# Last pair's softmax interleaved with the first expert units, and a reordered end of the expert phase

## The edit

Only the order of steps changes, and at the very end the engine of one eviction and one signal. Pair 7's softmax, formerly all ahead of unit 0, is dealt over units 0 to 3: `max` and `exp` of half 0 ahead of unit 0, its `inv` and `mul` ahead of unit 1, half 1's `max` and `exp` ahead of unit 2, its `inv` and `mul` ahead of unit 3; `pt`, `pv` and `op` shift with them over units 3 to 7. At the end, `g` of unit 78 goes ahead of `h` of unit 79. The last `y` signals after its lower bank and again after its upper one; ScalarE evicts the lower, VectorE the upper, and VectorE's eviction stands between the additions `rows` 0,0 and `rows` 0,1.

```diff
-    between = {0: [m[0][0], m[0][1], m[1][0], m[1][1], m[0][2], m[0][3], m[1][2], m[1][3]],
-               3: [("pt", last, 0), ("pt", last, 1)], 4: [("pv", last, 0), ("pv", last, 1)], 5: [("pv", last, 2), ("pv", last, 3)],
-               6: [("op", last, 0), ("op", last, 1)], 7: [("op", last, 2), ("op", last, 3)]}
+    between = {0: [m[0][0], m[0][1]], 1: [m[0][2], m[0][3]], 2: [m[1][0], m[1][1]], 3: [m[1][2], m[1][3], ("pt", last, 0)],
+               4: [("pv", last, 0), ("pt", last, 1)], 5: [("pv", last, 1), ("pv", last, 2)], 6: [("pv", last, 3), ("op", last, 0), ("op", last, 1)],
+               7: [("op", last, 2), ("op", last, 3)]}
...
+            ahead = n == UNITS - 1
+            if ahead:
+                s.append(("g", *order[n - 1]))
             s.append(("h", k, t))
-            if n > 0:
+            if n > 0 and not ahead:
                 s.append(("g", *order[n - 1]))
...
-                s += [("fin", t)] if t == 0 else [("rows", 0, 0), ("rows", 0, 1), ("fin", t), ("rows", t, 0), ("rows", t, 1)]
+                s += [("fin", t)] if t == 0 else [("rows", 0, 0), ("fin", t), ("rows", 0, 1), ("rows", t, 0), ("rows", t, 1)]
...
+        y_lower = sem("y_lower")
...
+                    if m == 0 and (k, t) == (BLOCKS - 1, FTILES - 1):
+                        last.then_inc(y_lower, 1)
                 last.then_inc(y_done, 1)
...
             def finish(t):      # ScalarE
-                act.wait_ge(y_done, nth["y", BLOCKS - 1, t])
+                if t == FTILES - 1:
+                    act.wait_ge(y_lower, 1)
+                else:
+                    act.wait_ge(y_done, nth["y", BLOCKS - 1, t])
                 act.wait_ge(consts_ready, 1)
-                for m in range(DC if t == FTILES - 1 else 1):
-                    nc.scalar.activation(yt[:, m, t * FT:(t + 1) * FT], ps[:, Y_BANK + 2 * t + m, :], ACT.Identity, bias=sb2s[:, m:m + 1]
-                                         ).then_inc(yt_ready[t], 1)
+                nc.scalar.activation(yt[:, 0, t * FT:(t + 1) * FT], ps[:, Y_BANK + 2 * t, :], ACT.Identity, bias=sb2s[:, 0:1]
+                                     ).then_inc(yt_ready[t], 1)
...
             def finish(t):      # VectorE
-                if t == FTILES - 1:
-                    return
                 dve.wait_ge(y_done, nth["y", BLOCKS - 1, t])
```

## What the kernel has to compute

```python
xn = layernorm(x)
# 16 heads in 8 pairs: pairs 0 and 1 local windows, pairs 2 to 7 "sinkhorn" buckets
dots2 = einsum(bq, concat[bk_r, bk]) * dh ** -0.5
sink_out = einsum(softmax(dots2), concat[bv_r, bv])
attn = concat[local_out, sink_out] @ w_out + b_out
# experts: 2 shared (hidden 512), 64 routed (hidden 64, top 8), computed densely
h = silu(xn @ W1 + B1) @ W2 + B2
routed = sum over e of cw_e * h_e
out = x + attn + routed + shared
```

## Baseline

| | before |
|---|---|
| median of 3 runs | 489.21 us |
| the profiled execution's own time | 489.58 us |
| its span on the slowest core, core 6 | 488.0 us |
| spans of the eight cores | 485.6 to 488.0 us |
| TensorE busy (matmul) | 470.0 us, 96% |
| VectorE, ScalarE, GpSimd busy | 331.6, 279.9, 113.4 us |
| TensorE busy from 262 to 476 us | 213.85 of 214 us |
| granted TensorE clock, mean of core 6 | 0.989 |

### One profiled run, no edit

The page is one execution under the profiler, slowest core; times in us unless marked ns, Lnnn a source line. Parts: engine busy times, 40 slices in busy tenths (PEclk is TensorE's granted clock), DMA queues, the critical chain, the costliest instruction groups (busy, mean ns, idle before and its releaser), DMA issues.

```text
span 488.0 us, 10963 instructions; the slowest of 8 cores (485.6 to 488.0 us)
## 1 busy us (share of the span) xinstructions
PE 470.0 (96%) x3583; PEld 400.5 (82%) x3583; DVE 331.6 (68%) x602; ACT 279.9 (57%) x506; POOL 113.4 (23%) x103
## 2 busy tenths in 40 slices
PE   6789999999999999999999999999999999999995
PEld 6668888998989889898987888888788888888874
DVE  4558678897869868697662424776677767776674
ACT  2537337747577565765776455555555555555533
POOL 4046404104040040400161132222222232222200
PEclk9789999999999999999999999999999999999999
DMA  7943200101010010020030011211111111210002
GB/s 189 311 129 104 90 2 1 46 2 41 6 46 3 1 46 1 1 80 12 1 87 23 23 44 46 63 44 44 44 54 56 44 43 46 65 43 23 1 2 86
DMA packets 12726, 24.28 MB, mean 50 GB/s; under 512 B 1152, under 2 KB 5376, under 8 KB 12544
## 3 DMA queue, kind: packets, MB, share of 16 engines
q1 hardware_dynamic: 12096, 22.42, 15.5%
q10 hardware_dynamic: 576, 1.17, 1.0%
HBM read 20.44 MB, written 1.05 MB: 44 GB/s over the span
## 4 chain that ended last, share of the span: by engine, by line
PE 85%; DVE 6%; issue 3%; ACT 2%; DMA 1%; DVEq 0%; POOL 0%; ACTq 0%; POOLq 0%
PE ps L586 23%; PE ps L588 22%; PE ps L587 22%; PE ps L671 5%; PE ps L749 4%; PE ps L701 3%; PE ps L726 2%; PE ps L734 2%; DMA xb<-in_x 1%; PE ps L716 1%; DVE pr L1120 1%; DVE rmax L1118 1%; DVE stats L1030 1%; ACT qz L932 1%; PE ps L773 1%
## 5 line engine op out<-in xcount | busy, mean ns | idle before, releaser
L990 ACT ACTIVATE slots_l<-ps,consts 128x512 f32<-128x512 f32 x80 | 54.9, 688 | 94.1 <-PE ps L588 93.2
L571 POOL TENSOR_TENSOR mixed_l<-rows_x,mixed_h 128x512 fp32r<-128x512 f32 x40 | 51.7, 1295 | 171.8 <-ACT mixed_h L981 171.8
L1243 DVE TENSOR_TENSOR slots_l<-slots_l 128x512 f32<-128x512 f32 x64 | 44.3, 693 | 55.1 <-ACT slots_l L990 55.1
L1249 DVE TENSOR_TENSOR wl<-slots_l,wh 128x512 fp32r<-128x512 f32 x80 | 54.9, 686 | 30.5 <-ACT wh L1001 30.5
L586 PE MATMUL ps<-wh,mixed_h 128*128 128x512 f32 x160 | 63.1, 394 | 2.1 <-DVE wl L1249 1.9
L586 PE MATMUL ps<-xh,mixed_h 128*128 128x512 f32 x160 | 62.7, 392 | 0.0
L587 PE MATMUL ps<-wl,mixed_h 128*128 128x512 f32 x160 | 62.5, 391 | 0.0
L588 PE MATMUL ps<-wh,mixed_l 128*128 128x512 f32 x160 | 62.5, 391 | 0.0
L588 PE MATMUL ps<-xh,mixed_l 128*128 128x512 f32 x160 | 62.4, 390 | 0.0
L587 PE MATMUL ps<-xl,mixed_h 128*128 128x512 f32 x160 | 62.3, 389 | 0.0
L893 ACT ACTIVATE kv<-ps 64x256 f32<-64x256 f32 (+1 forms) x72 | 39.7, 622 | 28.0 <-PE ps L588 27.5
(11 more groups left out here) (149 smaller groups left out, 946.5 us busy)
## 6 DMA issues: line engine op xcount, KB each, us to landing
rows_x<-in_block_w SPq DMA_DIRECT2D x40, 256.0 KB, 2.6
wst<-in_pair_w SPq DMA_DIRECT2D x8, 512.0 KB, 4.1
rows_x<-slots_l SPq DMA_DIRECT2D x32, 64.0 KB
featw<-in_feat_w SPq DMA_DIRECT2D x1, 1536.0 KB, 19.0
slots_l<-in_x SPq DMA_DIRECT2D x2, 512.0 KB, 13.9
acc<-in_own SPq DMA_DIRECT2D x1, 1024.0 KB, 20.8
out<-acc SPq DMA_DIRECT2D x4, 256.0 KB, 2.4
consts<-in_consts ACTq DMA_DIRECT2D x1, 566.0 KB, 14.0
```

Of the source, the lines that this page charges most:

```text
L571: nc.gpsimd.tensor_tensor(ffn_l[:, k % SLOTS, :], stage[:, k % SLOTS, :], ffn_h[:, k % SLOTS, :].bitcast(F32), ALU.subtract).then_inc(bloc ...
L990: nc.scalar.activation(hid[:, n % 2, :], psum("h", k, t), ACT.Silu, bias=bias[:, k:k + 1]).then_inc(*free_of(("h", k, t)))
L1243: nc.vector.tensor_tensor(src, src, cwb[:, r % 2, t * FT:(t + 1) * FT], ALU.mult).then_inc(hid_scaled, 1)
L1249: nc.vector.tensor_tensor(gw[:, n % 2, :], hid[:, n % 2, :], gh[:, n % 2, :].bitcast(F32), ALU.subtract).then_inc(g_ready, 1)
```

## On the chip

Run time went up by 0.99%.

The changed kernel is slower: 494.06 us (median) against 489.47 us for the kernel before, timed beside it; the ratio is 1.0099, with a 95% interval of 1.0088 to 1.011, or about 4.8 us: under 2%, but clear of the noise. A few executions of either kernel, in which one die ran at a lower granted clock, are left out of the ratio. The profiled execution took 493.9 us; its span on the slowest core is 492.4 us, where it was 488.0. Lines of the new kernel have other numbers: the bias matmuls are L845 (were L841), the subtraction in `max` is L1128 (L1120), the remainder `gw` is L1257 (L1249), and VectorE's eviction at the end is L1262. In the timelines, rows of weight loads (PEld) are left out, and other rows left out are marked with three points.

A forecast was written before the change was run, and what follows sets the result against it. The prediction took TensorE to bound the expert phase, so that a loss at its start reaches the end whole. It summed 489.2 + 1.85 (start) + 0.2 (end) to about 491.2 us, range 490.0 to 492.4.

The forecast's parts named there:

- Bank 0 is held, and the wait reaches the end: Expert phase's start: half 1's max holds bank 0, first product starts about 1.85 us later, and the loss reaches the end whole.
- 0.58 us gained by one exp less ahead of ScalarE's first silu: Expert phase's start: one exp fewer before the first silu, so VectorE's first remainder ends near 256.47 instead of 257.05 us.
- a gap of some 2.7 us: TensorE at the expert phase's start: a granted clock falling after this gap would add to the sum; no size given.
- No charge for the two extra table loads: ScalarE, expert phase's start: two extra function table switches fall into time TensorE needs for later units, so nothing is charged.
- The end gives nothing, and costs perhaps 0.2 us: Kernel's end: last product only some 0.25 us sooner, VectorE's upper eviction about 483.3 against 483.06; perhaps 0.2 us lost.

The follow-up runs named there:

- the new start alone: The kernel before with only the new dealing of the softmax over units 0 to 3, its end as before: 494.08 us, ratio 1.0094.
- the new end alone: The kernel before with only the new order of the last units and evictions, softmax all ahead of unit 0: 489.13 us, ratio 0.9998.

## Afterwards

### Why the prediction was wrong: the wait was seen, the clock behind it was not charged

The forecast was 491.2 us, range 490.0 to 492.4; the kernel took 494.06, against 489.47 before. A loss was rightly foreseen; it came out more than twice as large.

- **The main cause.** Dealing the softmax out put half 1's `max` (VectorE's reduction and subtraction of the row maximum) behind the first expert remainder on VectorE. Until that `max` is done, its scores hold PSUM bank 0, which the bias matmuls need. TensorE stood still for 2.9 us, and then worked for nearly 3 us at a granted clock of 0.50. With that one step ahead again and all else as changed the kernel took 490.49 us.
- **Bank 0 is held, and the wait reaches the end: right, and a little too small.** I predicted that the first expert product would start 1.85 us later than before. (My own steps, bias matmuls at 258.0 us and 0.95 us of work in them, give 258.95 and not 259.05, so 1.75.) With the gap filled by 11 useless matmuls, so that the clock stays up, it starts 2.13 us later: 8.25 against 6.12 us after the first projection `h` of the experts.
- **0.58 us gained by one exp less ahead of ScalarE's first silu: too much.** With half 1's `max` put back, the first product starts 0.38 us earlier (5.74 against 6.12). The table load that follows the exp did not start when the exp ended, but 0.16 us later, when TensorE had finished the first `h`.
- **The step that failed.** I named a falling clock behind "a gap of some 2.7 us" (it was 2.88) and said that it would add to the sum, but put neither its price into the sum nor room for it into the range. It costs 1.4 us: with the gap filled by the 11 matmuls the kernel took 492.69 us. The fall could be read beforehand from the kernel before, where the clock is 0.50 behind a wait of 2.29 us near its start. So could a bound on its price: the bias matmuls and the first product are about 2.4 us of full-speed work on TensorE, and at half speed throughout they would take 2.4 us more. With the 1.4 us that were measured the sum would have been 492.6, above the range already.
- **Left out altogether.** Between the first product and the end of the attention's last product TensorE loses 0.31 us more with the gap filled (28.36 - 8.25 against 25.92 - 6.12 us) and 0.56 us with half 1's `max` put back (26.10 - 5.74). There the turning of the probabilities (`pt`) and their product with the values (`pv`) are now cut into single pieces between units. Part of it is seen in the cutting: two pieces of 16 `pv` matmuls take 0.69 us each, where one of 32 takes 1.15. The rest was not taken apart. Another 0.55 us is lost in the 205 us that follow, though the new end gains 0.27 us in that stretch: the new start alone loses 0.69 us there (205.16 against 204.47), and its cause is open.
- **No charge for the two extra table loads: borne out to within some 0.3 us.** With half 1's `max` put back they are both still on ScalarE, 1.28 us each, and the attention's last product ends only 0.18 us later than before (26.10 against 25.92 us after the first `h`). Of the 0.56 us just named, the 0.25 us beyond the 0.31 may be theirs; that was not tested.
- **The end gives nothing, and costs perhaps 0.2 us: borne out.** 0.27 us are gained ahead of the last turns and 0.47 us lost between them. With the new end alone the kernel took 489.13 us, with an interval of -0.12% to +0.07% against before, in which a cost of 0.2 us cannot be told from none. The early halves mostly move the wait: 1.09 us ahead of the last product but one becomes 0.94 us ahead of the last, since the halves of the last unit still queue behind the evictions of tile 0.

Up to the attention's last product the 3.83 us lost are thus 2.13 for the wait, 1.39 for the clock and 0.31 for the stretch with the cut pieces.

### What to carry to other kernels

When work is spread over later steps, ask what each piece releases, not only what it delivers: a reduction that nobody needs yet may be what frees the buffer of the next stage, and then it belongs early, even where the rest of its chain may come late. A TensorE gap as long as the 2.88 us here that shows up in a forecast is to be charged twice, once for its length and once for the work behind it at half speed; here 2.1 us more of wait brought 1.4 us of slow matmuls. Whether the clock falls can be looked up in the trace of the kernel before, if it has a wait of that length somewhere. And a wait that is taken from the last unit but one need not be gained: here the last unit's chain stayed as it was, and of 1.09 us only 0.27 came through.

### What the runs showed of the hardware

- Behind a gap of 2.88 us on TensorE the granted clock went down to 0.50 on the slowest core, and its mean from 256 to 262 us was 0.72 to 0.77 on all eight; behind the gaps of 0.82, 0.94 and 1.09 us it stayed at 1.00. In the kernel before, waits of 2.27 to 2.40 us that end 23 to 26 us into the span are followed by 0.50 on all eight cores. Filled with 128x128 matmuls into a free bank, the stretch behind the long gap stayed at 1.00, so that adding about 2.4 us of useless work made the kernel 1.4 us faster.
- An f32 matmul of 128x128 is two instructions on TensorE, 0.11 us each from start to start (20 matmuls were 40 instructions in 4.4 us).
- ScalarE's table load does not run ahead of the wait of the activation that needs it: the second exp's load starts at 257.19, as soon as VectorE's subtraction is done, after 2.27 us of idling, so that its 1.28 us come behind the wait and not inside it. With half 1's `max` ahead, the load starts at 255.09 without idling.
